# A graph network's relation stage: each block of nodes closed inside the gather stream, with query, skip and new rows kept in DRAM

**Profiler page.** The page is one execution under the profiler, slowest core; times in us unless marked ns, Lnnn a source line. Parts: engine busy times, 40 slices in busy tenths (PEclk is TensorE's granted clock), DMA queues, the critical chain, the costliest instruction groups (busy, mean ns, idle before and its releaser), DMA issues. The chain is left out here.

```text
span 4302.8 us, 62945 instructions
## 1 busy us (share of the span) xinstructions
PE 2855.5 (66%) x19910; PEld 2542.4 (59%) x19911; DVE 2983.0 (69%) x7075; ACT 1294.5 (30%) x1568; POOL 2650.9 (62%) x2665
## 2 busy tenths in 40 slices
PE   3676667666746656666657466666666657997688
PEld 2566656665635555555556355565555547887566
DVE  4767776777666666666565577777777777996545
ACT  2323232323234444444441223222222313443100
POOL 3777777777537777777771477777777733554000
PEclk7566656665666676777679677777877768998799
DMA  2222222222234555545551233333333314541453
GB/s 73 61 62 62 60 61 60 60 58 58 49 77 118 140 143 138 137 129 140 144 145 55 79 105 105 104 105 104 104 104 105 104 54 98 116 114 46 117 181 88
DMA packets 163300, 415.61 MB, mean 97 GB/s; under 512 B 61299, under 2 KB 88271, under 8 KB 156840
## 3 DMA queue, kind: packets, MB, share of 16 engines
q0 software_dynamic: 95296, 224.30, 18.8%
q1 hardware_dynamic: 64404, 187.52, 16.5%
q10 hardware_dynamic: 3432, 1.61, 0.1%
HBM read 345.77 MB, written 67.48 MB: 96 GB/s over the span
## 5 line engine op out<-in xcount | busy, mean ns | idle before, releaser
L558 POOL DMA_INDIRECT e21G<-table,e21src x858 | 824.3, 961 | 391.0 <-issue 254.3
L558 POOL DMA_INDIRECT e0G<-table,e0src x858 | 821.4, 957 | 325.4 <-issue 251.2
L1533 POOL DMA_INDIRECT t1G<-table,t1idx x806 | 762.3, 946 | 324.9 <-issue 241.3
L1608 PE MATMUL t1psW<-t1CO,t1G 128*128 128x192 f32 x1612 | 443.8, 440 | 206.1 <-issue 181.0
L1608 PEld LDWEIGHTS t1psW<-t1CO,t1G 128*128 128x128 f32 x1612 | 379.2, 264 | 212.7 <-issue 182.9
L591 PE MATMUL e0psQ<-Q,e0OT 121*128 x1716 | 306.8, 317 | 39.5 <-issue 35.0
L591 PEld LDWEIGHTS e0psQ<-Q,e0OT 121*128 121x128 f32 x1716 | 304.7, 281 | 45.0 <-issue 45.0
L598 PE MATMUL e21psQ<-Q,e21OT 121*128 x1716 | 242.7, 289 | 98.5 <-DVE e21G L843 59.0
L1859 DVE TENSOR_TENSOR t1AT<-t1AT,t1psW 128x192 f32 x186 | 65.1, 350 | 342.7 <-PE t1psW L1608 342.5
L2287 POOL TENSOR_TENSOR e22Z<-e22Z,e22C 121x847 f32<-121x847 f32 (+1 forms) x104 | 200.2, 1956 | 166.3 <-ACT e22Z L2278 166.3
L598 PEld LDWEIGHTS e21psQ<-Q,e21OT 121*128 121x128 f32 x1716 | 208.7, 194 | 133.2 <-DVE e21G L843 88.1
(11 more groups left out here) (453 smaller groups left out, 5925.5 us busy)
## 6 DMA issues: line engine op xcount, KB each, us to landing
e22C<-counts SPq DMA_DIRECT2D x26, 1487.0 KB
llC<-planes SPq DMA_DIRECT2D x52, 743.5 KB
Q<-in_type_p SPq DMA_DIRECT2D x62, 416.0 KB
counts<-X SPq DMA_DIRECT2D x13, 1487.0 KB
planes<-SKIP SPq DMA_DIRECT2D x26, 743.5 KB
counts<-RES SPq DMA_DIRECT2D x13, 1487.0 KB
e0G<-table,e0src POOLq DMA_INDIRECT x858
e21G<-table,e21src POOLq DMA_INDIRECT x858
```

Source lines behind the costliest of these rows:

```text
L558: nc.gpsimd.indirect_dma_start(out=G[:, u, t, 0:width], out_offset=None, in_=table, in_offset=bass.IndirectOffsetOnAxis(ap=src[:, u, t:t + ...
L1533: nc.gpsimd.indirect_dma_start(out=G[:, q % 2, t, :], out_offset=None, in_=table, in_offset=bass.IndirectOffsetOnAxis(ap=idx[:, q * GT + t ...
L1608: mmi = nc.tensor.matmul(psW[:, k % 2, 0:WIN * NBAS], G[:, q % 2, t, :], CO[:, k % 2, i].rearrange("p b w -> p (b w)"), start=(i == 0), st ...
```

**Old kernel.**

| | us |
|---|---|
| time, median of 3 | 4309.91 (4303.96 to 4313.04) |
| the profiled execution: its time, its span | 4304.6, 4302.8 |
| busy in it: TensorE, VectorE, GpSimd, ScalarE | 2855.5, 2983.0, 2650.9, 1294.5 |
| indirect gathers of the relation stage, x806 | 762.3 busy, 324.9 idle ahead of them |

**Task.**

```python
def reference(x, src, dst, edge_attr_13, edge_type_64, edge_weight1, ...):
    edge_index = jnp.stack([src, dst])
    x = _layernorm(x + _L0_gnn_ref(x, edge_index, edge_attr_13, ...))             # attention with edge features
    x = _layernorm(x + _L1_gnn_ref(x, edge_weight1, ..., src, dst, edge_type_64)) # the relation stage
    x = _layernorm(x + _L2_gnn_ref(x, edge_index, Wq1, bq1, Wk1, ...))            # two transformer convolutions
    x = _layernorm(x + _L3_gnn_ref(x, edge_index, ...))                           # two graph convolutions
    return x

def _L1_gnn_ref(x, norm, weight, w_comp, h_bias, loop_weight, src, dst, etypes):  # weight: 8 bases, 128 x 128
    a = w_comp[etypes]
    z = x[src]
    msg = sum(a[:, b:b + 1] * (z @ weight[b]) for b in range(8)) * norm
    return relu(segment_sum(msg, dst) + h_bias + x @ loop_weight)

# first lines of the layer behind it: made from the new x in the relation stage
q, k, v, skip = x @ Wq1 + bq1, x @ Wk1 + bk1, x @ Wv1 + bv1, x @ Ws1 + bs1
```

**Modification.** A block of nodes is closed once its last edge can have passed: `fin` gives for each block the first slot that starts at least eight tiles behind the tile where the block's edges end on average (the last block's is the end of the stream). In that slot and the six behind it, each engine does its part of the block between its pieces of the stream, with single buffers, and the norm uses the statistics instructions. The buffers lie in SBUF beside the edge types, whose second buffer is gone. The sums' PSUM banks lend their other half to the layer's rows and projections. Query, skip and new rows of each block are stored to a table in DRAM, and the next stage loads them at its start. A test ahead of the stream sends the data to the general path if any block's edges come later than its slot. The diff, cut:

```diff
@@ -518,6 +521,8 @@
             for u in range(2):
                 e = sp.value_load(g["steps_i"][0:1, SMAX + u:SMAX + u + 1], min_val=0, max_val=E)
                 load_edges(sp, a, src[:, u, :], "src_p", e, sources_in[u])
+            if not gat:
+                sp.dma_start(Q[:], g["rest_table"][:, 0:D].rearrange("(b p) f -> p b f", p=BN)).then_inc(S["queries_in"], 16)
...
@@ -579,6 +584,8 @@
 
             pe.sem_inc(S["slots_free"], 2 * NG)
             spread_targets(0, True)
+            if not gat:
+                pe.wait_ge(S["queries_in"], 16)
...
@@ -639,6 +646,8 @@
             act.wait_ge(S["one_set"], 1)
             take_local(0)
             one_hot(0)
+            for k, x in enumerate(() if gat else (g["SKIP"], g["X"])):
+                act.dma_start(x[:], g["rest_table"][:, (k + 1) * D:(k + 2) * D].rearrange("(b p) f -> p b f", p=BN)).then_inc(S["rest_in"], 16)
...
+            if not gat:
+                act.wait_ge(S["rest_in"], 32)
...
+    def slot_behind(tile):
+        q, t = divmod(tile, GT)
+        return q * NBT + sum(1 for b in TB if b[0] < t)
+
+    def first_tile(slot):
+        return slot // NBT * GT + TB[slot % NBT][0]
+
+    fin = [min(NSL, slot_behind(min(NT, -(-(E * (n + 1)) // (NB * 128)) + LAG))) for n in range(NB)]
+    END = NSL + 7
...
-        typ = room(g["Q128"], 0, 64, 2 * GT * 128, I32).rearrange("p (u e) -> p u e", u=2)
+        typ = room(g["Q128"], 0, 64, GT * 128, I32)
+        at = GT * 128
+        XO, yb, z = (room(g["Q128"], at + k * D, BN, D) for k in range(3))
+        at += 3 * D
+        rows = room(g["Q128"], at, BN, 4 * D)
+        at += 4 * D
+        stats, mean_var = room(g["Q128"], at, BN, 6), room(g["Q128"], at + 6, BN, 2)
+        late = room(g["Q128"], at + 8, 1, 2 * NB).rearrange("p (k n) -> p k n", k=2)
+        at += 8 + 2 * NB
+        assert at <= NB * D
...
+        psX, psY = psT[:, 256:256 + BN], psT[:, 384:384 + BN]
+        psR = psW[0:BN, :, 256:256 + D]
+        psP = psW[0:BN, :, 256:512]
...
-            load_types(1)
...
-            for q in range(1, NGR + 2):
-                if q + 1 < NGR:
-                    sp.wait_ge(S["types_ready"], q)
+            for k in range(1, END):
+                q, b = divmod(k, NBT)
+                if b == 1 and q + 1 < NGR:
+                    sp.wait_ge(S["types_ready"], q + 1)
                     load_types(q + 1)
-                while n < NB and slot_of[n * NCHUNK + NCHUNK - 1] + 1 < q * NBT:
-                    if n == NB - 1:
-                        sp.wait_ge(stored[0], NJ * 16)
-                        sp.dma_start(X[:], table.rearrange("(b p) f -> p b f", p=BN)).then_inc(S["x_in"], 16)
+                for m in range(NB):
+                    if fin[m] - 5 == k:
+                        if m >= 1:
+                            sp.wait_ge(S["var_ready"], m)
+                        sp.dma_start(XO, table[m * BN:(m + 1) * BN]).then_inc(S["old_in"], 16)
+                    if fin[m] + 3 == k:
+                        sp.wait_ge(S["x_ready"], m + 1)
+                        sp.dma_start(rest_table[m * BN:(m + 1) * BN, 2 * D:3 * D], z).then_inc(S["new_stored"], 16)
+                    if fin[m] + 6 == k:
+                        sp.wait_ge(S["used"], 2 * m + 2)
+                        sp.dma_start(table2[m * BN:(m + 1) * BN], rows[:, 0:2 * D]).then_inc(S["rows_out"], 16)
+                        sp.dma_start(rest_table[m * BN:(m + 1) * BN, 0:2 * D], rows[:, 2 * D:4 * D]).then_inc(S["rows_out"], 16)
+                if n < NB and slot_of[n * NCHUNK + NCHUNK - 1] + 2 <= k:
                     sp.wait_ge(S["copied"], (n + 1) * NCHUNK)
                     sp.dma_start(counts[n], MX[n % 2]).then_inc(stored[n % 2], 16)
                     sp.wait_ge(S["narrowed"], n + 1)
                     sp.dma_start(planes[n], CP).then_inc(S["plane_stored"], 16)
                     n += 1
-            sp.wait_ge(stored[1], NJ * 16)
+            for u in range(2):
+                sp.wait_ge(stored[u], NJ * 16)
             sp.wait_ge(S["plane_stored"], NB * 16)
-            sp.wait_ge(S["x_in"], 16)
-            for c in range(NB):
-                sp.wait_ge(S["used"], c + 1)
-                sp.dma_start(table2[c * BN:(c + 1) * BN], rows[:, c % 2, :]).then_inc(rows_stored[c % 2], 16)
-            for u in range(2):
-                sp.wait_ge(rows_stored[u], NJ * 16)
+            sp.wait_ge(S["new_stored"], NB * 16)
+            sp.wait_ge(S["rows_out"], NB * 32)
...
+            def turn_old(n):
+                pe.wait_ge(S["old_in"], (n + 1) * 16)
+                bank_read()
+                nc.tensor.transpose(psX, XO, eye[0:BN, 0:BN]).then_inc(S["x_turned"], 1)
+                turned[1] = n + 1
+
+            def turn_new(n):
+                pe.wait_ge(S["x_ready"], n + 1)
+                bank_read()
+                nc.tensor.transpose(psY, z, eye[0:BN, 0:BN]).then_inc(S["new_turned"], 1)
+                turned[2] = n + 1
+
+            def layer_rows(n, k):
+                if k >= NSL:
+                    pe.wait_ge(S["added"], NSL)
+                    pe.wait_ge(S["used"], 2 * n)
+                if n == 0:
+                    pe.wait_ge(S["weights_in"], 144)
+                pe.wait_ge(S["x_copied"], n + 1)
+                for m in range(NBAS):
+                    nc.tensor.matmul(psR[:, k % 2, :], AT[:, m, n * BN:(n + 1) * BN], bases[:, m, :], start=(m == 0), stop=False)
+                nc.tensor.matmul(psR[:, k % 2, :], xT[:], loopw[:], start=False, stop=True).then_inc(S["rows_done"], 1)
+
+            def projections(n, h, k):
+                if k >= NSL:
+                    pe.wait_ge(S["added"], NSL)
+                    pe.wait_ge(S["rows_used"], n + 1)
+                pe.wait_ge(S["new_copied"], n + 1)
+                nc.tensor.matmul(psP[:, k % 2, :], xn[:], qw[:, h * 2 * D:(h + 1) * 2 * D], start=True, stop=True).then_inc(S["made"], 1)
+
+            def finish(k):
+                for n in range(NB):
+                    if fin[n] == k:
+                        turn_old(n)
+                    if fin[n] + 1 == k:
+                        layer_rows(n, k)
+                    if fin[n] + 3 == k:
+                        turn_new(n)
+                    if fin[n] + 4 == k:
+                        projections(n, 0, k)
+                    if fin[n] + 5 == k:
+                        projections(n, 1, k)
 
             pe.wait_ge(S["ready"], 1)
             nc.tensor.matmul(psT[0:1, 0:NB], ones[:, 0:1], deg[:], start=True, stop=True)
@@ -1604,6 +1681,7 @@
                     pe.wait_ge(gathered[q % 2][b], (q // 2 + 1) * 16 * len(tiles))
                     if k >= 2:
                         pe.wait_ge(S["added"], k - 1)
+                    finish(k)
                     for i, t in enumerate(tiles):
                         mmi = nc.tensor.matmul(psW[:, k % 2, 0:WIN * NBAS], G[:, q % 2, t, :],
                                                CO[:, k % 2, i].rearrange("p b w -> p (b w)"), start=(i == 0), stop=(t == tiles[-1]))
@@ -1613,46 +1691,8 @@
             while c < NC:
                 count(c)
                 c += 1
-            pe.wait_ge(S["x_in"], 16)
-            pe.wait_ge(S["weights_in"], 144)
...
-            turn_old(0)
-            pe.wait_ge(S["added"], NSL)
-            for b in range(NB + 5):
-                if b + 1 < NB:
-                    turn_old(b + 1)
-                if b < NB:
-                    layer_rows(b)
-                if 4 <= b < NB + 4:
-                    turn_new(b - 4)
-                if b >= 5:
-                    projections(b - 5)
+            for k in range(NSL, END):
+                finish(k)
 
...
+            def finish(k):
+                for n in range(NB):
+                    if fin[n] == k:
+                        act.wait_ge(S["x_turned"], n + 1)
+                        if n >= 1:
+                            act.wait_ge(S["rows_done"], n)
+                        nc.scalar.copy(xT[:], psX).then_inc(S["x_copied"], 1)
+                    if fin[n] + 1 == k:
+                        act.wait_ge(S["var_ready"], n + 1)
+                        nc.scalar.activation(mean_var[:, 1:2], mean_var[:, 1:2], ACT.Sqrt).then_inc(S["rooted"], 1)
+                    if fin[n] + 3 == k:
+                        act.wait_ge(S["new_turned"], n + 1)
+                        if n >= 1:
+                            act.wait_ge(S["made"], 2 * n)
+                        nc.scalar.copy(xn[:], psY).then_inc(S["new_copied"], 1)
...
             j = 0
             q = 0
+            k = 0
             for c in range(NC):
                 n, part = c // NCHUNK, c % NCHUNK
+                while k <= slot_of[c]:
+                    finish(k)
+                    k += 1
...
+            while k < END:
+                finish(k)
+                k += 1
...
+            def take_rows(n, k):
+                dve.wait_ge(S["rows_done"], n + 1)
```

(151 more changed lines are left out.)

19 lines of the change are left out of this document (removed).

**Predicted.** The prediction took GpSimd's issue of gathers to bound the stream. From 4310 us it took 88 for the moved closing and added 12 for late type loads and 4 for queries, giving 4238 us, range 4215 to 4280.

**Outcome.** New time over old: 1.0409, so slower.

The changed kernel took 4482.72 us in the median (4480.55 to 4485.13), against 4309.59 us before: a ratio of 1.0409, 95% interval 1.0396 to 1.0422. It is 173 us slower.

What follows compares the result with a forecast made beforehand.

Steps and rivals of the forecast that it cites:

- GpSimd bounds the stream, and both other engines have room for the closing: Gather stream: GpSimd issues 161 gathers in 200 us, 1.24 us each; TensorE and VectorE are busy 63% of the time.
- Moving the closing saves 88 us: Behind the stream: closing the 26 blocks takes 101.3 us; moved into the stream, all but the last block's 13 us goes.
- The chain of the last block: End of the stage: the last block's closing stays behind the stream as a chain of single steps, estimated at 13 us.
- One buffer and the queue of loads give back 12 us: In the stream: type loads queue behind a count store or late step, stopping GpSimd in some blocks; 12 us allowed.
- The single buffer is what gives time back: Edge types in the stream: now having one buffer was named with load queueing as the source of the 12 us.
- Waiting for the queries costs the next stage 4 us: Next stage's start: loading 1.6 MB of queries takes about 11 us, but gathers run up to 66 tiles ahead; 4 us.
- The way to end slower: In the stream: closing steps between TensorE, ScalarE and VectorE stall 26 blocks by 8 us, 208 us; about 4430; slower 0.04.

**Why the prediction was wrong.**

The prediction was 4238 us, range 4215 to 4280; the kernel took 4482.7 us and was 4.1% slower than before. Nearly all of the error lies in one term.

**The main cause.** The load of a group's edge types stands too late in the order in which SyncE issues its transfers. A group has three slots, and SyncE's list has one step for each slot. TensorE makes the coefficients of group q+1, for which it needs their edge types, behind the sums of slot 3q; the load of these types stands at step 3q+1 of the list, behind the count stores and the closing's loads and stores of earlier steps, which SyncE issues one after the other and for each of which it first waits until another engine has done that slot's work. With this load alone moved one group earlier in the list, and all else of the change kept, the kernel took 4215.1 us: the one place is worth 268 us, more than the whole loss of 173. With the load taken out of SyncE's list altogether and issued by ScalarE, it took 4220.9 us.

How a late load looks is seen in the timeline of the changed kernel. ScalarE is done with the group before at 1613.65 (1611.97 + 1.68), so the buffer is free. SyncE stands at the load of a block's old rows (L1518) until VectorE has finished with the buffer (L1861, 1625.14), and only then issues the types, at 1625.67; ScalarE turns them into one-hot rows (L1710, L1712), and TensorE goes on with the coefficients (L1579) at 1634.64, after 9.10 us of idle time. GpSimd then stands 4.81 us before its next gather (L1561):

```profile
1611.97 1.68 ACT L1712 ACTIVATE SKIP<-SKIP,t1off 64x1664 bf16<-64x1664 bf16 x1
...
1625.14 0.15 DVE L1861 TENSOR_SCALAR Q<-Q 121x1 f32<-121x1 f32 x1
1625.32 0.30 SPq L1518 DMA_DIRECT2D Q<-table  x1
...
1625.67 0.47 SPq L1496 DMA_DIRECT2D Q<-in_type_p  x1
...
1631.19 1.68 ACT L1710 ACTIVATE SKIP<-Q,t1off 64x1664 bf16<-64x1664 int32 x1 [4.78 <-DMA Q<-in_type_p]
...
1634.64 1.20 PE L1579 MATMUL t1psC<-t1wcp,SKIP 64*128 64x8 bf16 x39 [9.10 <-ACT SKIP L1712]
...
1639.80 0.94 POOL L1561 DMA_INDIRECT t1G<-table,t1idx  x1 [4.81 <-PE t1psW L1686]
```

This feeds itself, as the waits are read: the steps that SyncE waits for are VectorE's, VectorE waits for TensorE's sums, and these wait for the types. Worked out from the timeline, as the time from ScalarE's last read of the buffer to the issue of the load into it, 42 of 61 loads were issued over 6 us late, and the median was 8.9 us; with the load moved none was, and the median was 1.7 us, which is ScalarE's second pass over the types. TensorE waited 474 us for the types, where it had waited 120.9, and GpSimd, which bounds the stage, 264.9 us for TensorE, where it had waited 4.0 us.

**Point by point.**

- *GpSimd bounds the stream, and both other engines have room for the closing.* Right. With the load in time, GpSimd does 161 gathers in the 200 us from 1600 as before, while TensorE's busy time there rises from 125 to 138 us (at a granted clock of 0.76 instead of 0.70) and VectorE's from 125 to 140, some 2.7 us a block where 2.6 were put. The closing does not slow the gathers. (31 tiles of 1.24 us are 38.4 us a block, not the 39 given; nothing hangs on it.)
- *Moving the closing saves 88 us.* Right in size. The chain of the last block was put at 13 us, without a working, and took 10.6, so it is in part luck that this term came out. With the load in time GpSimd's idle time between the stages falls from 129.95 to 37.8 us, by 92.2, and the kernel is 90 us faster than before. In the changed kernel it fell by only 77.4 us, since TensorE was behind: its last sum was added 24.0 us after the last gather's issue ended (2556.0 - 2532.0), against 11.5 us before.
- *One buffer and the queue of loads give back 12 us.* This is the step that failed, and with it the direction. The 12 us had no working behind them. In the changed kernel GpSimd waited 261 us more for TensorE than before (264.9 against 4.0); with the load in time the same term is nothing. The prediction named the right place: a type load queued behind a count store or a late step, TensorE waiting, GpSimd stopping. But it took these for delays of some blocks, most of which the two groups that GpSimd may run ahead swallow. It did not hold the load's step against the slot of its use, which are 3q+1 and 3q: with the stores and closing steps ahead of it the load is late as a rule, not by chance. A lead absorbs a delay once; a delay of over 6 us in 42 of 61 groups lowers the rate of the whole stream.
- *The single buffer is what gives time back.* Wrong part of the change. In the kernel before, with one buffer and the load early, the time was 4307.8 us, that of the kernel before (4305.7); with one buffer and the load late it was 4377.0, and with two buffers and the load late 4391.4. So the late place costs 72 to 86 us with nothing closed in the stream, when only count stores stand ahead of it. The rest of the 268 us, by subtraction, comes when the closing's transfers stand ahead of it as well.
- *Waiting for the queries costs the next stage 4 us.* It cost too little to be told apart. In the changed kernel the first product came 29.4 us behind the first gather instead of 14.2, and the gathers ran ahead: with the type load in time GpSimd waited 4.3 us for TensorE in the whole of that stage, against 6.4 before. All that follows the first gather took 1898.3 us there, against 1896.0 before, while among the kernels that close nothing in the stream it spreads from 1893 to 1903. The 4 us had no working behind them either.
- *The way to end slower: the steps of each block pass between TensorE, ScalarE and VectorE, with a type load between them, and stall every block by more than the lead; 8 us in each of 26 blocks, 4430 us, chance 0.04.* Half right. The stall came in most blocks (GpSimd stood over 2 us for TensorE in the gathers of 20 of the 26), and its size was near: 208 us were put, and GpSimd's wait grew by 261. But the steps between the engines do not make it. ScalarE's wait for VectorE before each root was 109.7 us in the changed kernel; in the run of 4215.1 us all these steps are present, ScalarE waited even longer for them, 142.5 us, and nothing was lost. What makes the stall is the load behind SyncE's waits. The chance was too small for what the trace before could show: between 1200 and 2270 us SyncE stood 388 us at the count stores until ScalarE had made the counts, so a load set behind such waits was likely to go out late.

**What to carry to other kernels.**

A queue that issues in order is an engine with a program of its own: for each load hold its place in that order against the slot in which its data is used, and count what every transfer ahead of it waits for. Put prefetches ahead of stores that wait for results, or on another queue; a second buffer does not cure a load that is issued late. And when an allowance for lost lead is made, ask whether the delay comes once or in every group, for a lead pays for it only once.

**What the runs showed of the hardware.**

How long a type load takes depends much on the stores that are in flight beside it. In the changed kernel one that was issued at 1605.34, behind two small stores, was being used at 1610.26, 4.9 us later. The next but one went out right behind a block's counts (1487.0 KB) and planes (743.5 KB), and took 15.7 us:

```profile
1640.37 0.30 SPq L1530 DMA_DIRECT2D planes<-SKIP  x1
1640.71 2.46 SPq L1496 DMA_DIRECT2D Q<-in_type_p  x1
...
1656.42 1.68 ACT L1710 ACTIVATE SKIP<-Q,t1off 64x1664 bf16<-64x1664 int32 x1 [10.59 <-DMA Q<-in_type_p]
```

Over the whole stage ScalarE stood waiting for 44 loads. The 23 with no count or plane store issued in the 12 us ahead of them were in use 4.3 to 6.1 us after their issue; for the 21 with one the median was 16.2 us. So the stores add some 11 us to a load that is already late; for a load issued in time they are hidden.

Most of this is not the order within one queue. With the load issued by ScalarE on a queue of its own, and the stores on SyncE's, a load that went out 2 us behind the stores was used 12.9 us after its issue:

```profile
1642.25 0.37 SPq L1525 DMA_DIRECT2D counts<-X  x1
1642.67 0.37 SPq L1527 DMA_DIRECT2D planes<-SKIP  x1
...
1644.49 0.47 ACTq L1710 DMA_DIRECT2D Q<-in_type_p  x1
...
1657.42 1.68 ACT L1707 ACTIVATE SKIP<-Q,t1off 64x1664 bf16<-64x1664 int32 x1 [0.21 <-DMA Q<-in_type_p]
```

Worked out from the DMA packets of that run, 36 loads with under 0.1 MB of SyncE's transfers beside them had landed 3.2 to 4.5 us after their issue, and 24 with over 0.8 MB beside them 7.4 to 13.7 us after it, median 12.1. A queue of its own spares the load the waits of the engine that issues the stores, but not their traffic. The Trainium skill, page "DMA: Bandwidth & Descriptors", section on queues, rings and completion order, says that on each DMA engine the descriptors of a queue are consumed in ring order. The 15.7 us against 4.9 us would fit that, but they do not show it, since on its own queue the load was slowed nearly as much; at most the 3 us between 15.7 and 12.9 can be put down to the order.
